# Expert lists in SBUF by one load, weights loaded by a loop over experts, one table word per tile

## What was changed

All lists are loaded to SBUF by one DMA, in a layout of slots in which the list of tile x is column x of 128 partitions; VectorE copies the three words of a tile's list to a ring `kept`, four tiles ahead of the tile whose first layer TensorE is at. Gathers are issued five tiles ahead instead of six. SyncE's loop runs over the 64 experts: it loads an expert's weights when the results of the last tile of the expert eight before are made, and counts landed experts on one semaphore. One table word per tile, read by TensorE, ScalarE and VectorE, holds the numbers that each of them needs in that iteration. The table of x for the end stage is loaded in seven pieces, one behind every eight experts. In the slot arithmetic of the graph stage VectorE has three more small operations.

```diff
-AHEAD = 6
+AHEAD = 5
...
-    LROWS = CAP + P
-    NSLOT = NEXP * LROWS
+    TPE = CAP // P
+    NSLOT = NEXP * CAP
     TMAX = (2 * N + NEXP * (P - 1)) // P + 1
     TLOOP = -(-(TMAX + 1) // RING) * RING
-    CE, CJ = RING.bit_length() - 1, (RING * NEXP).bit_length() - 1
+    EB = NEXP.bit_length() - 1
+    XMAX = NEXP * TPE - 1
...
+        lists_s = big[:, LT:LT + NSLOT // P * 4].bitcast(I32).rearrange("p (r c) -> p r c", c=4)
...
+            sp.dma_start(lists_s[:, :, :].rearrange("p r c -> p (r c)"), lists.rearrange("(p r) c -> p (r c)", p=P)).then_inc(list_in, 16)
             last = sp.value_load(last_i[0:1, 0:1], min_val=1, max_val=TMAX)
-            with sp.Fori(0, TLOOP // RING) as i:
-                with sp.If(i * RING < last + 1):
-                    for s in range(RING):
-                        t = i * RING + s
-                        with sp.If(t < last + 1):
-                            code = sp.value_load(tile_i[0:1, 0, ds(t, 1)], min_val=0, max_val=(8 * NEXP * RING) - 1)
-                            e = sp.snap((code >> CE) & (NEXP - 1))
-                            j = sp.snap((code >> CJ) & (CAP // P - 1))
-                            ws = sp.snap(code & (RING - 1))
-                            sent, used, at = sp.to_reg(i * 16 + 16), sp.to_reg(t + 1), sp.snap(e * LROWS + j * P)
-                            sp.wait_ge(tiles_ready, 1)
-                            sp.wait_ge(y_out[s], sent)
-                            sp.wait_ge(tile_done, used)
-                            sp.dma_start(lt[:, s, :], lists[ds(at, P), :]).then_inc(list_in[s], 16)
-                            with sp.If(j == 0):
-                                sp.dma_start(w1s[:, ds(ws, 1), :, :].rearrange("p s k h -> p (s k) h"),
-                                             w1[ds(e, 1), :, :].rearrange("e (k p) h -> p (e k) h", p=P)).then_inc(w_in[s], 16)
-                                sp.dma_start(w2s[:, ds(ws, 1), :, :].rearrange("p s k d -> p (s k) d"),
-                                             w2[ds(e, 1), :, :].rearrange("e (k p) d -> p (e k) d", p=P)).then_inc(w_in[s], 16)
-                                sp.dma_start(b2s[:, ds(ws, 1), :].rearrange("p s d -> p (s d)"),
-                                             b2[ds(e, 1), :].to_broadcast([P, D])).then_inc(w_in[s], 16)
-                            with sp.Else():
-                                sp.sem_inc(w_in[s], 48)
-                for h, pieces in enumerate((range(0, NPC // 2), range(NPC // 2, NPC))):
-                    with sp.If(i == h + 1):
-                        for j in pieces:
-                            sp.dma_start(F[:, j * BLK7:(j + 1) * BLK7, :], blocks(xtab, j * BLK7, BLK7)).then_inc(x_in, 16)
+            def load_weights(e, s):
+                sp.dma_start(w1s[:, s, :, :], w1[ds(e, 1), :, :].rearrange("e (k p) h -> p (e k) h", p=P)).then_inc(w_in[s], 16)
+                sp.dma_start(w2s[:, s, :, :], w2[ds(e, 1), :, :].rearrange("e (k p) d -> p (e k) d", p=P)).then_inc(w_in[s], 16)
+                sp.dma_start(b2s[:, s, :], b2[ds(e, 1), :].to_broadcast([P, D])).then_inc(w_in[s], 16)
+            for s in range(RING):
+                load_weights(s, s)
+            for s in range(RING - 2):
+                sp.wait_ge(w_in[s], 48)
+                sp.sem_inc(w_landed, 1)
+            with sp.Fori(1, NEXP // RING) as i:
+                for s in range(RING):
+                    e = i * RING + s
+                    freed = sp.value_load(ends_i[0:1, ds(e - RING, 1)], min_val=2, max_val=2 + TMAX)
+                    landed = sp.to_reg((i + (0 if s < 2 else 1)) * 48)
+                    sp.wait_ge(tiles_ready, 1)
+                    sp.wait_ge(y_ready, freed)
+                    load_weights(e, s)
+                    sp.wait_ge(tiles_ready, 1)
+                    sp.wait_ge(w_in[(s - 2) % RING], landed)
+                    sp.sem_inc(w_landed, 1)
+                sp.dma_start(F[:, ds((i - 1) * BLK7, BLK7), :], xtab[ds((i - 1) * (BLK7 * P), BLK7 * P), :].rearrange("(b p) d -> p b d", p=P)).then_inc(x_in, 16)
+            for s in range(RING - 2, RING):
+                sp.wait_ge(w_in[s], NEXP // RING * 48)
+                sp.sem_inc(w_landed, 1)
...
-            def fetch(t, i, s):
+            def fetch(t, s):
                 with pool.If(t < last + 1):
-                    listed, turned = pool.to_reg(i * 16 + 16), pool.to_reg(t + 1)
+                    turned = pool.to_reg(t + 1)
                     pool.wait_ge(tiles_ready, 1)
-                    pool.wait_ge(list_in[s % RING], listed)
+                    pool.wait_ge(lists_kept, turned)
                     pool.wait_ge(tx_done, turned)
-                    pool.indirect_dma_start(xg[:, s % RING, :], None, xtab, bass.IndirectOffsetOnAxis(ap=lt[:, s % RING, 0:1], axis=0)
+                    pool.indirect_dma_start(xg[:, s % RING, :], None, xtab, bass.IndirectOffsetOnAxis(ap=kept[:, s % RING, 0:1], axis=0)
                                             ).then_inc(xg_in[s % RING], 16)
             for t in range(AHEAD):
-                fetch(t, 0, t)
+                fetch(t, t)
             with pool.Fori(0, TLOOP // RING) as i:
                 with pool.If(i * RING < last + 1):
                     for s in range(RING):
...
                             done = pool.to_reg(t + 3)
                             pool.wait_ge(tiles_ready, 1)
                             pool.wait_ge(y_ready, done)
-                            pool.indirect_dma_start(ytab, bass.IndirectOffsetOnAxis(ap=lt[:, s, 1:2], axis=0), yo[:, s, :], None,
+                            pool.indirect_dma_start(ytab, bass.IndirectOffsetOnAxis(ap=kept[:, s, 1:2], axis=0), yo[:, s, :], None,
                                                     bounds_check=2 * N - 1, oob_is_err=False
                                                     ).then_inc(y_out[s], 16)
-                        fetch(t + AHEAD, i + (s + AHEAD) // RING, s + AHEAD)
+                        fetch(t + AHEAD, s + AHEAD)
...
-            def gelu(t, s):
-                code = act.value_load(tile_i[0:1, 0, ds(t, 1)], min_val=0, max_val=(8 * NEXP * RING) - 1)
-                e = act.snap((code >> CE) & (NEXP - 1))
+            def expert_before(t):
+                return act.snap(act.value_load(tile_i[0:1, 0, ds(t, 1)], min_val=0, max_val=((XMAX + 1) << 2 * EB) - 1) & (NEXP - 1))
+            def gelu(t, s, e):
...
+                            e = expert_before(t)
                             turned(t + 1, s + 1)
-                            gelu(t - 1, s - 1)
+                            gelu(t - 1, s - 1, e)
...
-            def slots_of(t):
-                return parts_of(pe.value_load(tile_i[0:1, 1, ds(t, 1)], min_val=0, max_val=RING * RING - 1))
-            def parts_of(code):
-                return pe.snap(code & (RING - 1)), pe.snap((code >> CE) & (RING - 1))
-            def layer1(t, i, s):
-                pe.wait_ge(w_in[s % RING], i * 48 + 48)
+            def slot_before(t):
+                return pe.snap(pe.value_load(tile_i[0:1, 0, ds(t, 1)], min_val=0, max_val=((XMAX + 1) << 2 * EB) - 1) & (RING - 1))
+            def layer1(t, s):
                 pe.wait_ge(w1_ready, t + 1)
                 pe.wait_ge(h1_ready, t * HK + HK)
                 pe.wait_ge(tiles_ready, 1)
...
                                   start=(k == 0), stop=(k == HK - 1))
                 m.then_inc(tile_done, 1)
-            def tiles_from(i, s, slots):
+            def tiles_from(i, s):
                 t = i * RING + s
                 with pe.If(t < last):
-                    ws, ws_before = slots or parts_of(pe.snap(next_code, min_val=0, max_val=RING * RING - 1))
                     turn(t + 1, i + (s + 1) // RING, (s + 1) % RING)
-                    layer1(t, i + s // RING, s % RING)
+                    layer1(t, s % RING)
+                    layer2(t - 1, s - 1, slot_before(t))
                     if s < RING:
-                        following = slots_of(t + 1)
-                    else:
-                        pe.reg_mov(next_code, pe.value_load(tile_i[0:1, 1, ds(t + 1, 1)], min_val=0, max_val=RING * RING - 1))
-                    layer2(t - 1, s - 1, ws_before)
-                    if s < RING:
-                        tiles_from(i, s + 1, following)
+                        tiles_from(i, s + 1)
                 with pe.Else():
                     with pe.If(t < last + 1):
-                        ws, ws_before = slots or parts_of(pe.snap(next_code, min_val=0, max_val=RING * RING - 1))
-                        layer2(t - 1, s - 1, ws_before)
+                        layer2(t - 1, s - 1, slot_before(t))
             turn(0, 0, 0)
             turn(1, 0, 1)
-            layer1(0, 0, 0)
-            next_code = pe.alloc_register("next_code")
-            pe.reg_mov(next_code, pe.value_load(tile_i[0:1, 1, 1:2], min_val=0, max_val=RING * RING - 1))
+            layer1(0, 0)
             with pe.Fori(0, TLOOP // RING) as i:
```

(118 more changed lines are left out.)

## The computation

```python
m = segment_sum((feats * rsqrt(deg_out))[src], dst) * rsqrt(deg_in)
x = m @ W_gc + b_gc + feats @ W_res + b_res
vals, idx = top_k(x @ Wg + bg, 2); gates = softmax(vals)
# rows of x listed by expert, at most CAP = 1024 for each of the 64 experts
h1 = gelu(einsum('ecd,edh->ech', rows, w1) + b1)
h2 = einsum('ech,ehd->ecd', h1, w2) + b2
y = x + sum over the two choices of gate * h2
out = layernorm(feats + batchnorm(y) * gamma + beta)
```

## The kernel as it stood

| what | value |
|---|---|
| time, median of 3 runs | 1867.81 us (1864.18 to 1876.56) |
| the profiled execution | 1875.79 us, span 1873.9 us |
| PE busy | 1548.6 us (83% of the span) |
| DVE busy | 1099.8 us (59%) |
| ACT busy | 973.6 us (52%) |
| POOL busy | 524.8 us (28%) |
| DMA moved | 187.47 MB, mean 100 GB/s |
| scatters to `ytab`, one per tile of the expert stage | 124 |
| DMA rate in most slices of the expert stage | 183 to 238 GB/s |

### Its profile

One profiled execution on the slowest core, in us unless ns is written; L12 is line 12 of the kernel. 1 busy time (PEld: TensorE's weight loads), 2 busy tenths in 40 slices (PEclk: granted clock), 3 DMA queues, 4 the chain that ended last, 5 costly groups with the idle time before them and its releaser, 6 DMA issues.

```text
span 1873.9 us, 43623 instructions
## 1 busy us (share of the span) xinstructions
PE 1548.6 (83%) x11580; PEld 1270.2 (68%) x11581; DVE 1099.8 (59%) x2369; ACT 973.6 (52%) x1579; POOL 524.8 (28%) x449
## 2 busy tenths in 40 slices
PE   5674766799999999999999998588999898998442
PEld 4462655577777777777777776477888787877342
DVE  7572898867777677676776775232333333333485
ACT  1150665877777677777677674232333333333237
POOL 2537640010211011011011021334444454444100
PEclk9796887899999999999999999799999999999765
DMA  7201115300000000000000000576666656655564
GB/s 246 78 19 46 45 59 193 113 24 12 23 11 12 23 11 23 11 12 23 11 12 23 11 20 12 157 238 226 194 192 209 194 183 198 211 165 196 201 227 137
DMA packets 163727, 187.47 MB, mean 100 GB/s; under 512 B 33876, under 2 KB 131959, under 8 KB 163522
## 3 DMA queue, kind: packets, MB, share of 16 engines
q1 hardware_dynamic: 143666, 149.93, 25.0%
q0 software_dynamic: 18144, 35.99, 6.3%
q10 hardware_dynamic: 1872, 1.02, 0.2%
HBM read 140.63 MB, written 51.34 MB: 102 GB/s over the span
## 4 chain that ended last, share of the span: by engine, by line
PE 60%; issue 11%; ACT 8%; DVE 8%; another core or an unknown queue 3%; SPq 3%; DMA 3%; DVEq 2%; ACTq 1%; POOLq 0%
PE banks L1012 27%; PE banks L1131 9%; PE banks L1122 8%; PE banks L1000 8%; ACT counts_r L752 4%; DVE work L1227 3%; PE banks L1104 2%; PE banks L920 2%; PE banks L901 2%; PE banks L1031 1%; ACT big L858 1%; ACT work L648 1%; SPq L500 1%; DMA work<-xtab,lt 1%
## 5 line engine op out<-in xcount | busy, mean ns | idle before, releaser
L752 ACT CAST counts_r<-banks 128x784 fp32r<-128x784 f32 x392 | 583.8, 1595 | 223.9 <-PE banks L1000 218.3
L1012 PE MATMUL banks<-parts_r,counts_r 128*128 128x512 f32 x2401 | 628.1, 408 | 36.8 <-ACT counts_r L752 32.9
L1012 PEld LDWEIGHTS banks<-parts_r,counts_r 128*128 128x128 f32 x2401 | 441.9, 192 | 142.9 <-issue 56.9
L1227 DVE TENSOR_TENSOR work<-edge,iota_two 128x1024 bf16<-128x1024 bf16 (+1 forms) x784 | 436.9, 624 | 111.0 <-PE banks L1000 101.2
L595 POOL DMA_INDIRECT lists<-entry,slot x98 | 115.4, 1178 | 712.6 <-DVEq L1468 662.7
L1131 PE MATMUL banks<-big,work 128*128 x992 | 245.3, 390 | 24.7 <-ACT work L819 23.1
L1122 PE MATMUL banks<-work 128*128 128x128 f32 x1984 | 250.9, 281 | 3.7 <-issue 2.1
L1122 PEld LDWEIGHTS banks<-work 128*128 128x128 f32 x1984 | 237.5, 196 | 9.8 <-issue 9.6
L1131 PEld LDWEIGHTS banks<-big,work 128*128 128x128 f32 x992 | 178.9, 190 | 62.1 <-issue 39.3
L1000 PEld LDWEIGHTS banks<-work 128*128 128x128 bf16 x3136 | 156.1, 99 | 84.4 <-issue 76.0
L1000 PE MATMUL banks<-work 128*128 128x98 bf16 x3136 | 194.2, 210 | 22.5 <-DVE work L1227 9.6
(11 more groups left out here) (206 smaller groups left out, 1147.5 us busy)
## 6 DMA issues: line engine op xcount, KB each, us to landing
work<-in_L_gnn_w_dram SPq DMA_DIRECT2D x64, 512.0 KB
big<-in_L_gnn_w_dram SPq DMA_DIRECT2D x64, 512.0 KB
ytab<-zeros SPq DMA_DIRECT2D x1, 12416.0 KB
big<-in_L_gnn_b_dram SPq DMA_DIRECT2D x64, 128.0 KB
restab<-big SPq DMA_DIRECT2D x7, 896.0 KB, 4.1
big<-xtab SPq DMA_DIRECT2D x7, 896.0 KB
res_mem<-restab SPq DMA_DIRECT2D x24, 256.0 KB, 2.7
xtab<-pair_mem SPq DMA_DIRECT2D x24, 256.0 KB, 2.2
```

Source lines behind the costliest of these rows:

```text
L752: nc.scalar.copy(counts[h][:, :, i * WB * WN:(i + 1) * WB * WN].rearrange("p b (h w) -> p h w b", h=2), built_ps[i % 2][:, :, 0:WB * WV // ...
L1012: last = pe.matmul(agg_ps[h], counts[h][:, b, :], parts[:, b, :], start=(b == 0), stop=(b == NB - 1))
L1227: return dve.tensor_tensor(hot, digits.rearrange("p (c t) -> p c t", t=2).unsqueeze(2).to_broadcast([P, c, n, 2]), iota_two[:, 0:n, :].uns ...
```

## Expected

TensorE was taken to set the pace in the expert stage. From 1867.8 us, 27 us of loop gain came off and 5 us were added (3 graph stage, 3 list load, less about 1 table arithmetic): about 1846 us, range 1816 to 1876.

## On the chip

The kernel now needs 0.56% more time.

The changed kernel took 1880.88 us (median of 39 runs) beside 1870.79 us for the kernel before (39 runs): the ratio is 1.0056, with a 95% interval of 1.0033 to 1.008. It is slower by about 10 us. 1846 us had been forecast.

The account below looks back on a forecast made before the run.

Parts of the forecast that it names:

- The gain in the loop: Expert stage: 0.48 us per tile over 124 tiles, about 60 us, is all that can be won; 27 us counted removable.
- The waits named: Expert stage, over 400 us: GpSimd's 42.3 us for lists disappears, and part of ScalarE's 54.5 us before its gelu.
- The first failed step: Start of the expert stage: one 1 MB load of all lists takes about 5 us, replacing a small one; charged 3 us.
- The second failed step: Expert loop: the rest of the 60 us, gather time, weight traffic and clock dips, stays; no charge for the end-stage table.
- The way to the other side: Expert loop: late scatters hold VectorE's weight copy, TensorE stalls 0.2 to 0.3 us on most tiles, near 1895 us; slower 0.15.
- The graph stage: Slot arithmetic: three short VectorE operations per pair of blocks, some 0.5 us times 25 pairs, mostly beside busy TensorE; charged 3 us.

## Looking back

### Why the prediction was wrong

**The gain in the loop was there.** The forecast took 27 us of the 60 us between an undisturbed tile and the mean tile as removable, by lists from SBUF, weights further ahead and an earlier gelu. From the first layer to the last transposes the changed kernel needs 540.0 us where the kernel before needed 549.3 us, although there are new stalls in it. With the table of x for the end stage loaded in two lumps again, as in the kernel before, and the first expert counted as landed earlier, the same stretch took 511.5 us (1190.01 to 1701.47 us): a gain of 37.8 us, more than the 27 us forecast. The waits named are gone: 42.3 us for lists and 54.5 us of issue ahead of the gelu are both near zero. With the two new losses mended in this way the kernel took 1839.39 us, 1.2% under the kernel before.

**The first failed step: the start was priced at 3 us and cost 14.7 us.** The forecast charged the load of all lists, about 5 us for 1 MB, less the first small list. The load did land in 4.9 us. What it did not follow is the order of SyncE's new program: all 24 loads of eight experts are issued first, and the first expert is counted as landed only then. The 24 issues, most of them over 1 us long from the eighth on, lasted from 1182.0 to 1208.2 us. The first layer began 28.2 us behind the list load instead of 13.5 us. This is the smaller of two causes of the measured outcome, and an experiment shows it: with the first expert counted behind the loads of three experts instead of eight (the early count), and nothing else changed, the first layer began 15.4 us behind the list load, the stage was 12.6 us shorter, and the kernel took 1860.11 us against 1870.01 us for the kernel before, no longer slower.

**The second failed step, and the main cause: the seven pieces, put at nothing.** The forecast let gather time and clock dips stay as they were, and did not speak of the table of x for the end stage, whose seven pieces of 0.9 MB went from two lumps to one behind every eight experts. Each of the seven is followed by two tiles that take 12 to 15 us together instead of about 8, 37 us in all; the two lumps of the kernel before cost 31.1 us for four tiles at 4.12 us, 14.6 us more than ordinary. By that count the new order costs 22 us; the experiments put it higher. With the pieces in two lumps again the stage from the list load to the last transposes was 29.1 us shorter with the early count (526.5 instead of 555.6 us) and 29.6 us without it, there on another chip, and beside the early count the time fell from 1860.11 to 1839.39 us. From the first layer on the sum is 28.5 us lost by the pieces against 37.8 us gained, and the start's 14.7 us make it the 5.4 us by which the changed kernel's stage is longer.

Why a piece stalls the loop: a gather lands late beside it, and the gather's lead is short. The forecast wrote that gathers start one tile later and took that for a risk only through VectorE. Counted gather by gather, the median from a gather's issue to the transposes that use it is 8.0 us in the kernel before and 4.7 us in the changed one, because it is issued five tiles ahead instead of six, in both kernels behind a scatter that waits for VectorE's result. A gather that meets a piece and two experts' weights landed 9.1 us after its issue, 0.09 us before its use, and TensorE waited 4.59 us for it. The granted clock, by the windows view (length, busy times, then clock, DMA share, GB/s), of the stretch with this stall, of the 4 us right behind the stall, and of the next stretch:

```profile
1354.00:1374.00 20.00, 15.27 (x86) 13.62 (x86) 6.24 (x14) 4.43 (x15) 8.08 (x8) 0.83 0.69 214
1368.50:1372.50 4.00, 4.00 (x19) 3.91 (x20) 0.00 (x0) 1.51 (x5) 0.00 (x0) 0.50 0.71 254
1374.00:1394.00 20.00, 19.81 (x133) 17.61 (x132) 8.25 (x20) 7.29 (x25) 9.67 (x10) 1.00 0.70 226
```

The mean is 0.83 in the stretch with the stall, 0.50 right behind the 4.59 us of idle time and 1.00 in the next stretch, and the sixteen matmuls after the stall took 3.67 us instead of 1.95 us: the lower of the two levels, 1.2 instead of 2.4 GHz. So a piece is paid for twice, by the wait and by the slow tile behind it. Two lumps are cheaper than seven pieces, it seems, because the overlap with a gather, and the slow tile, come less often: with the lumps the distances were ordinary where the five other pieces had stood. That the stall ends when the gather lands is shown by the landings; that a longer lead alone would take it away is not shown, since with gathers six tiles ahead and lists kept five ahead the rows were there 4.05 us early at one piece, but VectorE waited 86.2 us in 400 us for scatters and the kernel took 1901.3 us.

The Trainium skill, "DMA: Bandwidth & Descriptors", section "Queues, rings and completion order", states that each DMA engine takes turns, packet by packet, between the queues that have work. The trace agrees as far as it goes: between 1361.5 and 1368.5 us, while the late gather landed, the queue of the loads (q1) and that of gathers and scatters (q0) moved 1.60 and 0.46 MB side by side, although the piece had been issued 0.7 us after the gather; no view shows the order of single packets.

```profile
q1 hardware_dynamic: 1427, 1.60, 85.4%
q0 software_dynamic: 178, 0.46, 17.1%
```

**The way to the other side.** The forecast's strongest one, VectorE held up by scatters, did not happen at four tiles ahead (2.0 us of waits in 400 us), but did with lists kept five ahead (86.2 us). The kernel became slower in two other ways: by a start priced too low, and by the pieces, which were not named.

**The graph stage.** The forecast charged 3 us for the three added VectorE operations. Executions with the same code there reached the list load anywhere from 1173.2 to 1189.0 us on one chip, and the kernel before at 1181.3 us, so nothing that small can be read.

### What to carry to other kernels

Read a prefetch loop in program order and ask when the first buffer is announced, not when it lands: an announcement behind a batch of issues waits for the whole batch. Look for every bulk load that the change moves, even one that serves a later stage, and hold it against the lead of the gathers beside it in microseconds, not in tiles. A smaller distance of undisturbed tiles (3.96 to 3.74 us) is worth something only where the data keep up.

### What was not expected of the hardware

DMA issues by SyncE took 0.4 to 0.65 us each for the first seven and 0.4 to 2.7 us from the eighth on, mostly over 1 us, while 9.4 MB were under way: 26 us for 24 issues, one right behind the other. And reading a table word from SBUF between a copy and the gelu cost ScalarE about 0.7 us per tile in the kernel before (54.5 us in 82 places). Moving the read ahead of the copy's wait, with nothing else changed, left 1.8 us of idle time ahead of the gelu in the same 400 us and brought the distance of undisturbed tiles from 3.96 to 3.74 us.
